# A two-layer graph kernel: first pass without a preamble, x loaded into the sums, and a new order of one-hot sums, transposes and masks

**Trace summary.** The page is one execution under the profiler, slowest core; times in us unless marked ns, Lnnn a source line. Parts: engine busy times, 40 slices in busy tenths (PEclk is TensorE's granted clock), DMA queues, the critical chain, the costliest instruction groups (busy, mean ns, idle before and its releaser), DMA issues.

```text
span 1270.0 us, 42881 instructions
## 1 busy us (share of the span) xinstructions
PE 1109.4 (87%) x11073; PEld 958.6 (75%) x11085; DVE 1137.0 (90%) x3196; ACT 989.7 (78%) x3140; POOL 854.7 (67%) x916
## 2 busy tenths in 40 slices
PE   0499999999999999998588689999999999999994
PEld 0387777787878877887477578888888888888884
DVE  6699999999999999999899558888888998889996
ACT  4788888888888888774488557777778888888994
POOL 6777767776766667660577577777777777767750
PEclk9999999999999999999799989999999999999997
DMA  3344444444444444440366533355454555556676
GB/s 91 84 98 102 100 99 96 97 99 95 94 96 92 92 93 93 90 94 14 127 259 250 202 82 78 79 114 126 95 115 114 125 117 121 120 124 139 164 161 148
DMA packets 272231, 145.33 MB, mean 114 GB/s; under 512 B 189361, under 2 KB 240689, under 8 KB 272148
## 3 DMA queue, kind: packets, MB, share of 16 engines
q1 hardware_dynamic: 237172, 116.23, 33.8%
q0 software_dynamic: 25088, 25.74, 12.8%
q10 hardware_dynamic: 9888, 2.41, 0.9%
HBM read 104.55 MB, written 38.89 MB: 113 GB/s over the span
## 4 chain that ended last, share of the span: by engine, by line
DVE 30%; issue 24%; PE 12%; ACT 9%; POOL 9%; DVEq 6%; SPq 5%; DMA 3%; ACTq 0%; POOLq 0%
POOL rows L523 9%; PE ps_y L586 8%; DVE msg L895 6%; DVE acc L944 5%; DVE masked L880 4%; DVE hot L916 3%; ACT twice L715 3%; SPq L435 3%; ACT scratch L697 3%; ACT scratch L682 2%; DVE sums L1079 2%; PE ps_w L602 2%; DVEq L970 2%; DMA rows<-h_dram,idx 1%; PE ps_t L575 1%
## 5 line engine op out<-in xcount | busy, mean ns | idle before, releaser
L586 PE MATMUL ps_y<-w,masked 128*128 128x256 f32 x3136 | 723.6, 384 | 30.8 <-DVE msg L895 28.5
L586 PEld LDWEIGHTS ps_y<-w,masked 128*128 128x128 f32 x3136 | 582.8, 191 | 127.1 <-DVE msg L895 52.1
L523 POOL DMA_INDIRECT rows<-in_x,idx x392 | 383.9, 979 | 170.5 <-issue 126.8
L523 POOL DMA_INDIRECT rows<-h_dram,idx x392 | 379.8, 969 | 133.3 <-issue 126.0
L944 DVE TENSOR_TENSOR acc<-ps_w,acc 128x128 f32 (+2 forms) x784 | 264.3, 337 | 30.3 <-PE ps_w L602 7.8
L880 DVE TENSOR_TENSOR masked<-ps_t,mask 128x512 f32<-128x512 f32 x392 | 267.5, 683 | 21.6 <-PE ps_t L575 19.1
L895 DVE COPY_PREDICATED msg<-sel,ps_y 128x256 f32<-128x256 uint8 x588 | 257.4, 438 | 28.4 <-DVE msg L895 18.8
L602 PE MATMUL ps_w<-msg,hot 128*128 128x64 bf16 x2176 | 214.6, 193 | 8.0 <-DVE acc L944 8.0
L715 ACT ACTIVATE twice<-rows,shift,rstd 128x128 f32<-128x128 f32 x392 | 161.5, 482 | 76.9 <-DVE shift L871 69.8
L602 PE MATMUL ps_w<-low,hot 128*128 128x64 bf16 x2176 | 214.4, 192 | 0.0
L602 PE MATMUL ps_w<-rest,hot 128*128 128x64 bf16 x2176 | 214.3, 193 | 0.0
(11 more groups left out here) (99 smaller groups left out, 1103.8 us busy)
## 6 DMA issues: line engine op xcount, KB each, us to landing
mask<-mask_dram SPq DMA_DIRECT2D x784, 64.0 KB
x_dram<-acc SPq DMA_DIRECT2D x49, 256.0 KB, 2.0
h_dram<-shown SPq DMA_DIRECT2D x49, 256.0 KB, 2.0
x_part<-in_x SPq DMA_DIRECT2D x97, 128.0 KB
dense<-x_dram SPq DMA_DIRECT2D x42, 256.0 KB
out<-dense SPq DMA_DIRECT2D x42, 256.0 KB
rows<-in_x,idx POOLq DMA_INDIRECT x392
rows<-h_dram,idx POOLq DMA_INDIRECT x392
```

The source lines that it names most:

```text
L523: nc.gpsimd.indirect_dma_start(out=rows[:, s.u, t], out_offset=None, in_=table, in_offset=bass.IndirectOffsetOnAxis(ap=idx[:, s.u, t:t + 1 ...
L586: mm = pe.matmul(ps_y[s.u % 2][:, t].rearrange("e b o -> e (b o)"), masked[:, s.u % 2, p, t * P:t * P + P], weights(p), start=(p == 0), st ...
```

**Old kernel.**

| | before |
|---|---|
| profiled execution | 1271.76 us |
| its span | 1270.0 us |
| VectorE busy | 1137.0 us (90%) |
| TensorE matmul busy | 1109.4 us (87%) |
| ScalarE busy | 989.7 us (78%) |
| GpSimd busy | 854.7 us (67%) |
| VectorE busy, 300 to 500 us (first layer) | 198.10 of 200 us |
| VectorE busy, 900 to 1100 us (second layer) | 174.65 of 200 us |
| TensorE matmul busy, 900 to 1100 us | 192.64 of 200 us |
| granted TensorE clock, mean | 0.981 |

**Reference program.**

```python
h = relu(layernorm(x))
x = x + segment_sum(h[src] @ W0[edge_type], dst)            # 16 matrices of 64 x 64
h = relu(layernorm(x))
W1 = einsum('rb,bio->rio', w_comp, bases)                   # 8 bases
x = x + relu(segment_sum((h @ W1[r])[src], dst) + bias + h @ loop_weight)
```

**Patch.** Four parts. First, every engine begins pass 0 of the first layer at once; VectorE works through the preparations (`make_places`, `find_early`, `make_sources`, `count_passes`) at the ends of its steps 0 to 3, the gathers of the first four quads take their indices straight from `src_i`, and the weights `w1` are made after `mid`. Second, x is loaded by DMA straight into `acc`, and `add_x` and the clearing of `acc` are gone; where a window would reach ahead of the loaded x, `early` sends the first pass's sums to a dump and adds a pass. Third, TensorE takes `windows` first in its step. Fourth, VectorE does all four `add_window` before its two `mask_rows`. The third and the fourth part hold for both layers.

```diff
 # TensorE
                 def step(s):
                     turned, made_, won = s.back(L.turn_lag), s.back(L.prod_lag), s.back(L.win_lag)
+
+                    if won.live:
+                        windows(won)
                     if turned.live:
                         turn_rows(turned)
                     if made_.live:
                         products(made_)
-                    if won.live:
-                        windows(won)
...
+                layer_passes(pe, mybir.EngineType.PE, layer,
+                             lambda k: pipeline(pe, QUADS, L.win_lag, step, k, head=L.head, cuts=CUTS))
 # all engines
+        def layer_passes(eng, kind, layer, passing):
+            L = layers[layer]
+            if layer == 0:
+                passing(0)
+            with eng.Fori(1 - layer, load_passes(eng, kind, layer)) as k:
+                eng.wait_ge(L.start, k + layer)
+                passing(k)
 # VectorE
-                    if lx:
-                        add_x(x_of)
                     if lm:
                         split_rest(picked)
                     if lw:
+                        if first_pass:
+                            wait_for_x(won)
                         add_window(won, 0, at[0])
                     if lm:
                         split_low(picked)
...
                     if lw:
                         add_window(won, 2, at[2])
+                    if ln:
+                        offset(s)
+                    if lw:
+                        add_window(won, 3, at[3])
                     if lt:
                         mask_rows(turned, 0)
-                    if lw:
-                        add_window(won, 3, at[3])
-                    if ln:
-                        offset(s)
-                    if lt:
                         mask_rows(turned, 1)
...
+                    if first_pass and s.fixed and s.n < len(between):
+                        between[s.n]()
 # SyncE
                 if not s.fixed or s.n < NF // T:
-                    sp.dma_start(x_part[:, s.u],
+                    sp.dma_start(acc[:, bass.ds(first, T * D)].rearrange("p (t d) -> p t d", d=D),
                                  x[bass.ds(s.n * (T * P), T * P), :].rearrange("(t p) d -> p t d", p=P)).then_inc(L.x_in[s.u], 16)
 # GpSimd
+                    direct = s.fixed and s.n < RING
+                    if not direct:
+                        pool.wait_ge(L.idx_in[s.u], s.copies(16))
...
+                        at = index[:, s.n * T + t:s.n * T + t + 1] if direct else idx[:, s.u, t:t + 1]
```

More of the change, by code:

```diff
@@ L73, in uses, with copies @@
         return (self.turn + self.past * per_pass + (1 - ago)) * each
+    def copies(self, each):
+        per_pass = (self.total - self.u - 1) // RING
+        return (self.turn + self.past * per_pass) * each
 def window(s):
@@ L167, in two_layer_rgcn @@
         span = sb("span", [P, 2, ET], I32)
-        wide = sb("wide", [P, ET], I32)
         widest = sb("widest", [P, 1], I32)
         passes = sb("passes", [P, 1], I32)
+        passes0 = sb("passes0", [P, 1], I32)
+        early = sb("early", [P, 1], I32)
+        early_f = sb("early_f", [P, 1])
+        up = sb("up", [P, 2])
+        next_off = sb("next_off", [1, ET])
         off0 = sb("off0", [1, QUADS, T], I32)
@@ L219, in two_layer_rgcn @@
         shown = sb("shown", [P, RING, NG * D])
+        low_f = dense[:, 0, 0:ET]
+        wide = dense[:, 1, 0:ET].bitcast(I32)
+        ahead = dense[:, 2, 0:ET]
+        off_f = dense[0:1, 3, 0:ET]
         square_of_x1 = rows[:].rearrange("p (i r) t d -> p i (r t d)", i=2)
@@ L225, in two_layer_rgcn @@
         last_x1 = [shown[:, r] for r in range(RING)]
-        last_x1 += [x_part[:, 2 * r:2 * r + 2].rearrange("p i t d -> p (i t d)") for r in range(2)]
+        last_x1 += [spare[:, r] for r in range(2)]
         last_x1 += [w0[:].rearrange("k p b o -> k (p b o)")]
@@ L237, in two_layer_rgcn @@
         src_in = sem("src_in")
-        acc_zero = sem("acc_zero")
-        zero_made = sem("zero_made")
+        tail_zero = sem("tail_zero")
         made = sem("made")
+        types_in = sem("types_in")
+        drow_in = sem("drow_in")
+        mask_made = sem("mask_made")
+        lohi_made = sem("lohi_made")
+        ident_made = sem("ident_made")
+        is_b_made = sem("is_b_made")
+        src_h_made = sem("src_h_made")
+        w1_made = sem("w1_made")
         c_dve = sem("c_dve")
@@ L329, in two_layer_rgcn @@
         LAST_STORES = len(last_x1) + 1
-        X_LAG = 4
-        HALF_ACC = NT // 2 * D
+        X_AHEAD = 2
+        LOADED = QUADS - 1 - X_AHEAD
         def dense_tiles(s):
@@ L344, in load_passes @@
         def load_passes(eng, kind, layer):
-            count = passes1 if layer else passes
-            return nc.values_load(count[0:1, 0:1], engines=[kind], min_val=1, max_val=-(-NT // WINDOWS[0][1]) + layer,
+            eng.wait_ge(ready, 1)
+            count = passes1 if layer else passes0
+            return nc.values_load(count[0:1, 0:1], engines=[kind], min_val=1, max_val=-(-NT // WINDOWS[0][1]) + 1,
                                   skip_runtime_bounds_check_because="a span of node tiles over WIN")
@@ L418, in edge_loads, with step @@
             def edge_loads(L, layer, index):
[L419 to L427, removed]
+                def step(s, x_too):
+                    i = s.back(-1)
+                    if i.live and i.had(RING):
+                        for h in range(2):
+                            sp.wait_ge(L.rows_in[i.u][h], i.uses(8 * T, ago=1))
+                            sp.sem_inc(held["sp"], 1)
+                        sp.dma_start(idx[:, i.u], index[:, bass.ds(i.n * T, T)]).then_inc(L.idx_in[i.u], 16)
                     m = s.back(L.turn_lag)
@@ L441, in step @@
                         show_loads(s.back(SHOW_LOAD_LAG))
[L442 to L445, removed]
+                    if x_too and m.live:
                         x_load(L, m)
@@ L448, in step @@
                     if c.live:
+                        if c.fixed and c.n == 0 and layer == 0:
+                            sp.wait_ge(is_b_made, B)
                         if c.had(RING):
@@ L454, in step, with passing @@
                         show_stores(s.back(SHOW_STORE_LAG))
[L456 to L459, removed]
+                def passing(k):
+                    x_too = layer == 0 and isinstance(k, int)
+                    pipeline(sp, QUADS, SHOW_STORE_LAG if layer else L.turn_lag + 1, lambda s: step(s, x_too), k,
+                             head=L.head, cuts=SHOW_CUTS if layer else ())
                     if layer == 1:
@@ L465, in edge_loads @@
                         sp.sem_inc(held["sp"], 1)
-            sp.wait_ge(ready, 1)
+                layer_passes(sp, mybir.EngineType.SP, layer, passing)
             sp.wait_ge(src_in, 16)
@@ L509, in _, with gathers @@
                 nc.gpsimd.memset(part_rows[r:r + 1], 1.0).then_inc(bias_made, 1)
-            def gathers(L, layer, table):
-                passes_r = load_passes(pool, mybir.EngineType.Pool, layer)
+            def gathers(L, layer, table, index):
                 def gather(s):
@@ L522, in gather @@
                     for t in range(T):
+                        at = index[:, s.n * T + t:s.n * T + t + 1] if direct else idx[:, s.u, t:t + 1]
                         nc.gpsimd.indirect_dma_start(
                             out=rows[:, s.u, t], out_offset=None, in_=table,
-                            in_offset=bass.IndirectOffsetOnAxis(ap=idx[:, s.u, t:t + 1], axis=0),
+                            in_offset=bass.IndirectOffsetOnAxis(ap=at, axis=0),
                         ).then_inc(L.rows_in[s.u][t // 2], 16)
[L528 to L533, removed]
+                layer_passes(pool, mybir.EngineType.Pool, layer,
+                             lambda k: pipeline(pool, QUADS, 0, gather, k, head=2))
+            pool.wait_ge(src_in, 16)
+            gathers(layers[0], 0, x, src_i)
             def mid(n):
@@ L561, in _ @@
                 pool.wait_ge(m_h_out[u], 16 * ((GROUPS - u + RING - 1) // RING))
-            gathers(layers[1], 1, h1_dram)
+            pool.wait_ge(src_h_made, 4)
+            gathers(layers[1], 1, h1_dram, src_h)
         @block.tensor
@@ L612, in step @@
                         products(made_)
-                    if won.live:
-                        windows(won)
[L616 to L620, removed]
+                layer_passes(pe, mybir.EngineType.PE, layer,
+                             lambda k: pipeline(pe, QUADS, L.win_lag, step, k, head=L.head, cuts=CUTS))
+            pe.wait_ge(ident_made, 1)
             pe.wait_ge(w0_in, 16 * 4)
@@ L766, in step, with passing @@
                         deviation(s)
-                with act.Fori(0, passes_r) as k:
-                    pass_start(act, L, k)
+                def passing(k):
                     if layer == 1:
@@ L772, in edge_scalars @@
                     pipeline(act, QUADS, L.pick_lag, step, k, head=L.head, cuts=CUTS)
```

(170 more changed lines are left out.)

79 lines of the change are left out of this document (26 added, 53 removed).

**After the run.** The kernel now needs 75.2% more time.

The kernel after takes 2229.05 us (2228.34 to 2229.62) against 1272.16 us before in the same runs: a ratio of 1.7521, 95% interval 1.749 to 1.7551. The forecast was slower, 1453 us with a range of 1370 to 1510; the loss is five times the one that was forecast.

What follows compares the result with a forecast made beforehand. VectorE was taken to set the pace in both edge layers. Steps rise to 6.7 and 6.3 us (x saving included), +206 us over 98 steps each, less 25 us at the beginning: 1272 + 206 - 25 = 1453 us, range 1370 to 1510.

Steps and rivals of the forecast that it cites:

- one pass of the first layer: First layer: counted as 98 steps, as in the second layer, with no time for a further pass.
- The stall in each step: Both layers' steps: VectorE idle about 1.4 us from fourth addition to masks; steps up 1.0 and 1.1 us, together +206 us.
- VectorE set the pace in both layers: Both edge layers: VectorE sets the step, 5.70 us in the first, 4.86 us of about 5.2 us in the second.
- The savings: Early start at the kernel's beginning, 25 us; addition of x gone from the first layer's steps, at most 39 us.
- The rival of the prediction: Masks in the steps: transposes ready in time, only savings remain, about 1235 us, gathers holding first layer; faster given 0.12.

**Why the prediction was wrong in size.**

**The step that failed: one pass of the first layer.** The prediction reckoned with one pass of 98 steps in each layer, as before, and gave no term to the change that put the first pass ahead of a loop from 1 to the number of passes. Here that loop ran its body once although the number is 1, so the first layer is done twice. Main cause of the measured outcome: with the loop of further passes left out the kernel took 1515.4 us instead of 2229.05, so the second pass costs 713.6 of the 957 us lost. One rival was that the flag `early`, which adds a pass where a window would reach ahead of the loaded x, asks for it; with `early` taken out of the number the kernel still took 2228.9 us. The other rival, that the number itself had grown, falls with the second layer: its loop runs from 0 to at least the same number, and ran once. The rows read ahead could not show this: in the kernel before, the loop began at 0, and a loop that runs at least once looks the same there as one that counts. The diff showed that the loop now starts at 1, so the question could have been asked. Why the loop runs its body when nothing is left to do stays open.

**The stall in each step: right in mechanism, a little too small.** The prediction said that VectorE would stand idle for about 1.4 us a step, because TensorE now puts the next quad's sums, which wait for VectorE's fourth addition, ahead of the transposes that VectorE's masks wait for. In the trace after, the step at 303.85 us shows just this chain: the fourth addition ends at 308.02, the second half of the sums begins at 308.07, the transposes at 308.61, the masks at 309.28, an idle 1.27 us; the step takes 6.64 us where 6.7 was forecast. The new order alone in the kernel before took 1563.5 us, 291 more. In the kernel after without the second pass, putting the old order back gave 1515.4 - 1234.2 = 281 us. The sum had allowed 1.4 x 98 + 1.1 x 98 = 245 us, so this term was 36 us short. By the start of the dense stage between the layers (721.5 us in the one, 570.6 us in the other) 151 us of the 278 us between the two spans fall in the first layer, 1.54 us a step, and 127 us behind it, 1.30 us a step.

The stall itself, 1.27 us, was not longer than forecast; two things that the sum left out account for a good part of what came on top. In the first layer VectorE's own new order costs about 0.2 us a step: with that order kept and TensorE's old one put back, the dense stage began at 590.0 us, 19.4 us later than with the old order on both. In the second layer the 4.86 us stood for every step, but it was read from a step without `show` (ReLU and residual of finished node tiles), which adds 0.69 us of VectorE work to 42 steps. Without the second pass, steps of the second layer without `show` took 6.36 us on average from first choice to first choice (58 intervals), near the 6.3 forecast, and those with it 6.87 (39 intervals); in the kernel before, 5.07 and 5.43.

That VectorE set the pace in both layers was also not right: in the second layer of the kernel before TensorE's matmuls were the busier (192.64 of 200 us against 174.65), and VectorE waited for them in part of its steps, as in the first row here. The direction did not hang on it, because the new order put the stall into VectorE's step in this layer too (second row, from the kernel after).

```profile
801.28 0.29 DVE L944 TENSOR_TENSOR acc<-ps_w,acc 128x128 f32 x1 [0.42 <-PE ps_w L602]
...
1804.21 1.29 DVE L970 TENSOR_TENSOR masked<-ps_t,mask 128x512 f32<-128x512 f32 x2 [1.27 <-PE ps_t L604]
```

The stall is one of order, not of work. The Trainium skill says, under "PSUM — Partial Sum Buffer", section "Engine vs sequencer instructions", that VectorE's queue is strictly first in, first out, and that matmuls start and complete in program order. The traces agree: VectorE's next choice, whose products had ended at 306.06 us, starts only behind the late masks (310.49 us), and the transposes, whose rows ScalarE had finished at 303.15 us, only behind the sums (308.61 us).

With only TensorE back in its old order the kernel took 1255.1 us: TensorE's half of the reordering carries 260 of the 281 us. TensorE's half without VectorE's was not run. By the order of the instructions it could not go on: a mask ahead of the fourth addition would wait for transposes behind sums that wait for this addition.

**The savings: right in direction, 26 us too large.** The prediction took off 25 us for the early start and 39 us for the addition of x. With the second pass and the new order out, these two parts give 1272.4 - 1234.2 = 38 us. No run has the two parts one by one, but the order of time tells them apart: of the 36.9 us between the two spans (1233.1 and 1270.0 us), the first addition of a window comes 15.6 us earlier (50.3 instead of 65.9 us), from there to the dense stage the first layer is 25.2 us shorter (520.3 instead of 545.5 us), and everything behind it is 3.9 us longer (662.5 instead of 658.6 us). So the beginning gave 15.6 us instead of 25, and the addition of x 0.26 us a step instead of 0.40. The 3.9 us don't lie where the second layer's weights are now made, as from the start of the dense stage to the second layer's first choice it takes 132.8 us against 133.1; they lie in the steps of the second layer, and their cause is open.

At the beginning, the first gather did start 20.6 us earlier (5.9 instead of 26.5 us), but VectorE still had its preparations between the steps until 42.7 us. The timeline of the kernel after at that place:

```profile
42.53 0.15 DVE L943 CUSTOM_DVE_ANT_0 passes<-passes 1x2 uint16<-1x2 uint16 x1
42.96 0.44 DVE L985 COPY_PREDICATED msg<-sel,ps_y 128x256 f32<-128x256 uint8 x1 [0.28 <-DVE passes L943]
```

In the steps, the prediction took the 0.40 us until the next instruction for the price of the addition of x. That instruction (`rest`, the first part of the split) waits for the end of the third choice, and the addition of x stood in this wait. The kernel before:

```profile
304.18 0.43 DVE L895 COPY_PREDICATED msg<-sel,ps_y 128x256 f32<-128x256 uint8 x1
304.50 0.48 DVE L931 SCALAR_TENSOR_TENSOR acc<-x_part,first_pass,acc 128x256 f32 x1
304.90 0.42 DVE L901 TENSOR_TENSOR rest<-msg 128x256 f32<-128x256 f32 x1
```

The kernel with one pass and the old order:

```profile
304.82 0.43 DVE L985 COPY_PREDICATED msg<-sel,ps_y 128x256 f32<-128x256 uint8 x1
305.29 0.43 DVE L991 TENSOR_TENSOR rest<-msg 128x256 f32<-128x256 f32 x1
```

From the third choice to `rest` it took 0.72 us, and without the addition of x it still takes 0.47: 0.25 us less, which is what the steps gained.

By these runs 1272.4 - 38 + 281 + 714 = 2229 us. The sum closes by construction, as each term is the difference of two runs that follow each other; independent of it are the 291 us of the new order in the kernel before and the length of the second pass in the trace, 725.8 to 1439.7 us.

The rival of the prediction was that the transposes are ready in time and 1235 us remain. With the loop and the order put right the kernel took 1234.2 us, but that the numbers agree is luck. The rival let the gathers hold the first layer at 5.1 us a step, and by its own terms that gives 1272 - 25 - 98 x 0.6 = 1188 us; measured were 5.37 us a step on average.

**What to carry to other kernels.**

When a pass is taken out of a loop and put ahead of it, ask how often the loop's body runs when nothing is left to do, and count the instructions of the first trace: three passes' worth of additions (1176 instead of 784) gave it away at once. When an engine's order is changed, write down for one step which instruction of each engine waits for which of the other; a round trip of addition, sums, transposes and masks within one step costs its whole length, here about 1.3 us of idle time in each of 196 steps, unless the waiting engine has something else in its order to do. Before an instruction is priced by the time to the next one, ask whether the next one could have started earlier: the addition of x took 0.40 us by that measure and gave back 0.25. Parts of a change that go in together should be timed apart: here a gain of 38 us stood behind two losses of 281 and 714 us.

**What the runs showed that was not expected.**

Moving the four additions ahead of the masks on VectorE, with TensorE's order as before, costs about 21 us (1255.1 against 1234.2 us), though the masks wait no longer than before (12.4 against 15.0 us of idle time). Of these, 19.4 us fall in the first layer (the dense stage begins at 590.0 instead of 570.6 us). One step there, third addition to next choice, with VectorE's new order:

```profile
303.53 0.36 DVE L1026 TENSOR_TENSOR acc<-ps_w,acc 128x192 f32 x1
303.80 0.15 DVE L961 TENSOR_TENSOR shift<-negm,rstd 128x4 f32<-128x4 f32 x1
304.02 0.36 DVE L1026 TENSOR_TENSOR acc<-ps_w,acc 128x192 f32 x1
304.31 1.29 DVE L970 TENSOR_TENSOR masked<-ps_t,mask 128x512 f32<-128x512 f32 x2
305.52 0.44 DVE L985 COPY_PREDICATED msg<-sel,ps_y 128x256 f32<-128x256 uint8 x1
```

The same with the old order on both engines:

```profile
301.34 0.36 DVE L1026 TENSOR_TENSOR acc<-ps_w,acc 128x192 f32 x1
301.61 0.68 DVE L970 TENSOR_TENSOR masked<-ps_t,mask 128x512 f32<-128x512 f32 x1
302.21 0.35 DVE L1026 TENSOR_TENSOR acc<-ps_w,acc 128x192 f32 x1
302.47 0.16 DVE L961 TENSOR_TENSOR shift<-negm,rstd 128x4 f32<-128x4 f32 x1
302.54 0.69 DVE L970 TENSOR_TENSOR masked<-ps_t,mask 128x512 f32<-128x512 f32 x1
303.14 0.44 DVE L985 COPY_PREDICATED msg<-sel,ps_y 128x256 f32<-128x256 uint8 x1
```

The same five instructions take 1.99 us up to the next choice, instead of 1.80. The fourth addition waits for the end of the third; a mask used to stand between them, and now only the short `shift` does. 0.19 us in each of 98 steps are 19 us, as much as the first layer lost.

A stall of over a microsecond in each step hardly lowers the granted TensorE clock: with one pass its mean over the run is 0.971 with the new order and 0.979 with the old one. The stretch from 100 to 300 us, first with the new order, then with the old one (busy us of matmuls, weight loads, VectorE, ScalarE and GpSimd with their instructions, granted clock, DMA share, GB/s):

```profile
100.00:300.00 200.00, 152.49 (x1336) 125.49 (x1334) 160.36 (x524) 146.31 (x705) 118.29 (x123) 1.00 0.37 82
100.00:300.00 200.00, 192.62 (x1811) 163.61 (x1809) 195.65 (x654) 181.74 (x885) 145.44 (x152) 1.00 0.47 100
```

The clock stays at its upper level (1.00, which is 2.4 GHz) in both, though the matmuls are busy for 40 us less.
